# First attention of a fused four-layer network: three softmax products on GpSimd, VectorE's order written out by hand, three copies moved from ScalarE to VectorE

## The chip, the cores and the metric

The kernel runs on 8 cores of one Trainium2 chip. Each core computes half of one of four images, and no core waits for another. The metric is the device time of the slowest core, in microseconds (us). The number to forecast is that time for the changed kernel.

## The reference, cut to what matters

Four small convolutional layers follow one another. Only the first stage of the first layer is touched, a self-attention inside windows of 7 x 7 pixels:

```python
def window_attention(x, wq, wk, wv, wo, go, bo):
    ...
    Qw = to_win(conv(xp, wq))          # (windows, 16 channels, 49 tokens)
    Kw = to_win(conv(xp, wk))
    Vw = to_win(conv(xp, wv))
    attn = jax.nn.softmax(jnp.einsum('bci,bcj->bij', Qw, Kw) * SCALE, axis=-1)
    ow = jnp.einsum('bij,bcj->bci', attn, Vw)
    ...
    return bn(conv(out, wo), go, bo, 1e-05)
x = window_attention(x, wq, wk, wv, wo, go, bo) + x
t = jax.nn.softmax(conv(x, wt, pad=1), axis=1)
x = jax.nn.silu(bn(conv(t, wp), gp, bp, 0.001)) + x
...
```

After it come a gate with a softmax over 8 channels, two depthwise and pointwise convolutions, three residual steps of 3 x 3 convolutions, a layer with a nine-tap attention, and a layer whose activation is a table of quadratics.

## The kernel before

The program has no scheduler. Every engine has its own instruction list, written in the order in which the engine runs it, and semaphores (`S[...]`) are the only links between the lists. An engine that waits for a semaphore holds everything behind it in its list.

The work of one core's first attention is 64 windows. They go in `GROUPS = 4` groups of 16 windows: a group is a tile of 113 partitions (two windows of 49 tokens, one at partition 0 and one at partition 64) by 8 slots by 49 keys, so 392 columns. For each group the steps are:

- TensorE `scores(i)` (L565) multiplies the windows by keys and value weights at once into two PSUM banks. Semaphore `s_mm`.
- VectorE takes the row maximum (L1045, tile `score_rows`) and writes scores minus maximum to the SBUF tile `scores` (L1049). Semaphores `s_max`, `s_sub`.
- ScalarE takes the exponential in place (L1389, `s_exp`), and copies the group's values out of PSUM in four pieces (L1394, `s_v`).
- VectorE sums the rows (L1036), takes the reciprocal (L1058, `s_rec`) and multiplies the group's 392 columns by it (L1060, `p_ready`). This last one is called the product here.
- TensorE `turn_probs(g)` (L577) transposes the probabilities; ScalarE copies the result out (L1400, `probs_turned`, `t_ev`); TensorE `attend(g)` (L594) multiplies by the values into the one bank `ATTEND_BANK`; ScalarE copies that out (L1405, `attended`, `pv_ev`).
- TensorE `project_out` (L618) applies the output weights, and VectorE adds the input and writes `map_a` (L1069). All later stages start from that tile.

TensorE's list is: four times `scores`, then turn 0, attend 0, turn 1, turn 2, attend 1, turn 3, attend 2, the first projection, attend 3, the other three projections. Before a turn stand 2, 2, 6 and 2 matmuls on a tile of zeros (`idle`, L537), whose results nobody reads. VectorE's list comes from one loop over the groups, `for i in range(GROUPS + 1)`, which issues the maximum of group i, the sum of group i-1, the subtraction of group i, then reciprocal and product of group i-1. ScalarE's list comes from a loop over `GROUPS + 2`, which issues exponential and values of group i, the turned copy of i-1 and the attended copy of i-2.

GpSimd has little to do in this stage. Its list is: zero several tiles, six tiny scalings, then

```python
pool.wait_ge(S["in_xp"], 32)
for m in (xp[:, :], x_pairs):
    nc.gpsimd.tensor_scalar(m, m, vcol("bo"), 1.0, ALU.add, ALU.mult).then_inc(S["xb"], 1)
for m in (PA, PB):
    nc.gpsimd.memset(m[:, :, :], 0.0).then_inc(S["zero_maps"], 1)
pool.wait_ge(S["s_mm"], GROUPS)
for m in X + HID:
    nc.gpsimd.memset(m, 0.0).then_inc(S["zero_maps"], 1)
```

`in_xp` counts two DMAs, the fifth and the sixth of SyncE's queue (`x_parity<-xp` and `near_products<-xq`, 392 KB each; `x_pairs` is a view of the tile `near_products`). The two additions (L455) feed L1069 and a later addition, the zeros of `PA` and `PB` (L457) the tiles `map_a` and `map_b`, and the last four memsets (L460) a tile that is first used in the stage after the gate.

Of the kernel before, what the change touches and what calls it, by code (L numbers as in the profile page):

```python
# [22 lines left out]
ALU = mybir.AluOpType  # L23
ACT = mybir.ActivationFunctionType
AX = mybir.AxisListType
# [3 lines left out]
MID, WIN = CH // 2, 7  # L29
# [4 lines left out]
CW = CROWS * HALF  # L34
# [7 lines left out]
TOK = WIN * WIN  # L42
GROUPS = NWIN // 4
SLOTS = 2 * QUARTERS
# [152 lines left out]
def program(nc, d):  # L197
    ctx = ExitStack()
    with ctx:
# [183 lines left out]
        def copies_needed(t):  # L383
# [8 lines left out]
            s_mm s_max s_sub s_exp s_v s_sum s_rec p_ready t_mm t_ev pv_mm pv_ev  # L392
            wo_mm x1_ready wt_mm gt_raw gt_in gt_step gt_sub gt_exp   gt_ready gt_tr gt_ev
# [4 lines left out]
            c1_mm y0_ready bn bn_agg mom tot_mm norm_step sd z_ready y_ready  # L398
# [5 lines left out]
            d2_mm x4_ready pair_f f2_mm sum1 sum2 y_done out_done""".split()  # L404
# [34 lines left out]
        def _(pool):  # L439
# [61 lines left out]
            for u in range(UNITS):  # L501
                pool.wait_ge(S["xh_ready"], u + 1)
                n = unit_width(u)
                nc.gpsimd.tensor_scalar(above[:, u, 0:n], xh[:, u, 0:n], BREAKS[0], None, ALU.is_ge  # L504
                                        ).then_inc(S["above"], 1)
                if u == FIRST_F:
                    pool.wait_ge(S["x4_ready"], 2)
                    nc.gpsimd.tensor_tensor(both[:, :], x4[:, :], x5[:, 0:CW], ALU.add).then_inc(S["sum1"], 1)
                    pool.wait_ge(S["sum1"], 1)
                    nc.gpsimd.tensor_scalar(both[:, :], both[:, :], vcol("f2b"), vcol("quant"), ALU.add, ALU.mult  # L510
                                            ).then_inc(S["sum2"], 1)
# [5 lines left out]
        def _(pe):  # L517
# [88 lines left out]
            def project_out(h, y):  # L606

                pe.wait_ge(S["in_gate"], 16)
                pe.wait_ge(S["pv_ev"], GROUPS // 2 * (y + 1))
# [72 lines left out]
            pe.wait_ge(S["gt_ready"], 1)  # L682
# [327 lines left out]
        def _(dve):  # L1010
# [22 lines left out]

            def row_sums(g):
# [4 lines left out]
            for i in range(GROUPS + 1):  # L1039
                if i < GROUPS:  # L1040
                    bk = SCORE_BANKS[i]
                    sv = psum[0:TALL, bk:bk + 2, 0:4 * KVW].rearrange("p n (s c) -> p n s c", c=KVW)
                    mx = srow[0:TALL, i, 0, :]
                    dve.wait_ge(S["s_mm"], i + 1)
                    nc.vector.tensor_reduce(mx, sv[:, :, :, 0:TOK], AX.X, ALU.max).then_inc(S["s_max"], 1)  # L1045
                    if i >= 1:
                        row_sums(i - 1)
                    dve.wait_ge(S["s_max"], i + 1)
                    nc.vector.tensor_tensor(sx[0:TALL, i, :, 0:TOK].rearrange("p (n s) t -> p n s t", n=2),  # L1049
                                            sv[:, :, :, 0:TOK], mx.rearrange("p (n s) -> p n s", n=2).unsqueeze(3)  # L1050
                                            .to_broadcast([TALL, 2, 4, TOK]), ALU.subtract).then_inc(S["s_sub"], 1)
                if i == GROUPS:
                    row_sums(i - 1)
                if i >= 1:
                    g = i - 1
                    pr = sx[0:TALL, g, :, 0:TOK]
                    dve.wait_ge(S["s_sum"], g + 1)
                    nc.vector.reciprocal(srow[0:TALL, g, 2, :], srow[0:TALL, g, 1, :]).then_inc(S["s_rec"], 1)  # L1058
                    dve.wait_ge(S["s_rec"], g + 1)
                    nc.vector.tensor_tensor(pr, pr, srow[0:TALL, g, 2, :].unsqueeze(2)  # L1060
                                            .to_broadcast([TALL, SLOTS, TOK]), ALU.mult).then_inc(S["p_ready"], 1)
# [5 lines left out]
            for h in range(2):  # L1067
# [24 lines left out]
                                    ).then_inc(S["gt_ready"], 1)  # L1092
# [101 lines left out]
            nc.vector.bn_aggr(norm[:, 0:2], stats[:, :, :].rearrange("p k s -> p (k s)")).then_inc(S["bn_agg"], 1)  # L1194
            dve.wait_ge(S["bn_agg"], 1)
# [152 lines left out]
            dve.wait_ge(S["sum2"], 1)  # L1348
# [4 lines left out]
        def _(act):  # L1353
# [31 lines left out]
            for i in range(GROUPS + 2):  # L1385
                if i < GROUPS:
                    act.wait_ge(S["s_sub"], i + 1)
                    t = sx[0:TALL, i, :, 0:TOK]
                    nc.scalar.activation(t, t, ACT.Exp, scale=MID ** -0.5).then_inc(S["s_exp"], 1)  # L1389
                    bk = SCORE_BANKS[i]  # L1390
                    for h in range(2):
                        svh = psum[64 * h:64 * h + TOK, bk:bk + 2, 0:4 * KVW].rearrange("p n (s c) -> p n s c", c=KVW)
                        for odd in range(2):
                            nc.scalar.copy(vb_sb[64 * odd:64 * odd + TOK, i, :, h, 32 * odd:32 * odd + MID]  # L1394
                                           .rearrange("p (n s) m -> p n s m", n=2),
                                           svh[:, :, odd::2, TOK:KVW]).then_inc(S["s_v"], 1)
                if 1 <= i < GROUPS + 1:
                    g = i - 1
                    act.wait_ge(S["t_mm"], g + 1)
                    nc.scalar.copy(at_sb[:, g].rearrange("p n t -> p (n t)"), psum[:, TURN_BANKS[g % 2], 0:4 * TALL]  # L1400
                                   ).then_inc(S["t_ev"], 1)
                if i >= 2:
                    g2 = i - 2
                    act.wait_ge(S["pv_mm"], g2 + 1)
                    nc.scalar.copy(owv[:, g2 // 2, 4 * (g2 % 2):4 * (g2 % 2) + 4],  # L1405
                                   psum[:, ATTEND_BANK, 0:4 * TOK].rearrange("p (x r c) -> p x r c", x=4, r=WIN)
                                   ).then_inc(S["pv_ev"], 1)
# [372 lines left out]
```

## Time and profile before

| what | value |
|---|---|
| median of 3 runs | 149.09 us (148.68 to 149.44) |
| the profiled execution, its own time | 148.92 us |
| span of its slowest core (core 0), first to last instruction | 146.8 us |
| spans of the eight cores | 145.0 to 146.8 us |
| busy share of the span: TensorE, VectorE, ScalarE, GpSimd | 86%, 59%, 49%, 23% |
| instructions in the slowest core | 3401 |

The time of an execution is taken from outside and is some 2 us longer than the span that the records cover. Busy shares are averages over stages that have different limits. The chain of waits is followed back from the last instruction: each piece of it is either work or a wait for the piece before. Times in a track of one core count from that core's first instruction.

### The profile page before, as it was taken

The numbers are of one execution on the slowest core, as the hardware profiler recorded it, in microseconds if no ns is written. First come the engines' busy times: TensorE is split into PE (matmuls) and PEld (weight loads), VectorE is DVE, ScalarE is ACT, GpSimd is POOL, SyncE is SP. The second block draws the span as 40 slices with busy tenths as digits, with TensorE's granted clock in tenths as the row PEclk, the third lists the DMA queues.
The fourth block names the chain that finished last, engine by engine and source line by source line (L and its number), as shares of the span: only waits on it lengthen the run. The fifth ranks groups of instructions, "written<-read, shape, count | busy, mean of one in ns | idle before, by whom it ended". The sixth has DMA issues, their size and how long they took to land.

```text
span 146.8 us, 3401 instructions; the slowest of 8 cores (145.0 to 146.8 us)
## 1 busy us (share of the span) xinstructions
PE 126.8 (86%) x1423; PEld 68.1 (46%) x1423; DVE 85.9 (59%) x197; ACT 71.6 (49%) x144; POOL 33.5 (23%) x48
## 2 busy tenths in 40 slices
PE   6985898997979699999989599998998897885791
PEld 4554676663334344454458474244354573322240
DVE  5399903349500576859753516835947835777951
ACT  4648830355364798758654457423007209915300
POOL 8619500000000000000016003404544006940300
PEclk9999999999999999999999999999999999999999
DMA  4799930000000000000000000000000000282001
GB/s 120 165 270 294 336 106 4 4 0 4 0 4 0 0 0 0 0 0 4 0 0 4 0 4 0 0 4 0 0 0 0 4 2 0 59 147 71 4 0 55
DMA packets 4510, 6.13 MB, mean 42 GB/s; under 512 B 768, under 2 KB 3344, under 8 KB 4496
## 3 DMA queue, kind: packets, MB, share of 16 engines
q1 hardware_dynamic: 4320, 5.91, 14.8%
q8 instruction: 11, 0.18, 0.5%
q10 hardware_dynamic: 176, 0.02, 0.1%
q14 instruction: 3, 0.02, 0.0%
HBM read 5.52 MB, written 0.40 MB: 40 GB/s over the span
## 4 chain that ended last, share of the span: by engine, by line
PE 57%; DVE 22%; ACT 7%; issue 4%; DMA 4%; SPq 2%; POOL 1%; DVEq 0%; ACTq 0%
PE psum L707 23%; DVE reached L1295 4%; PE psum L525 4%; DVE near_products L1229 3%; PE psum L926 3%; DMA weighted<-scratch 3%; PE psum L786 2%; PE psum L645 2%; PE psum L537 2%; PE psum L531 2%; SPq L431 2%; PE psum L875 2%; DMA qk_weights<-qk 1%; POOL weighted L494 1%; DVE weighted L1265 1%
## 5 line engine op out<-in xcount | busy, mean ns | idle before, releaser
L707 PE MATMUL psum<-keys_and_wv_then_pairs,w_w 128*64 128x392 f32 (+4 forms) x144 | 25.5, 506 | 1.3 <-DVE keys_and_wv_then_pairs L1147 1.1
L707 PEld LDWEIGHTS psum<-keys_and_wv_then_pairs,w_w 128*64 128x64 f32 x144 | 11.6, 135 | 14.5 <-issue 11.6
L926 PE MATMUL psum<-reached,act_tables 128*32 128x392 f16 (+2 forms) x288 | 14.4, 308 | 4.2 <-DVE reached L1295 4.1
L470 POOL COPY map_c<-keys_and_wv_then_pairs 32x392 f32<-32x392 f32 (+1 forms) x8 | 3.0, 371 | 60.3 <-DVE keys_and_wv_then_pairs L1184 59.8
L537 PE MATMUL psum<-idle_zeros 128*128 128x256 bf16 x91 | 14.5, 296 | 1.0 <-DVE table_warmer L1012 1.0
L537 PEld LDWEIGHTS psum<-idle_zeros 128*128 128x128 bf16 x91 | 8.3, 105 | 5.7 <-issue 3.1
L926 PEld LDWEIGHTS psum<-reached,act_tables 128*32 128x32 f16 x288 | 5.8, 95 | 10.8 <-DVE reached L1295 6.8
L707 PE MATMUL psum<-keys_and_wv_then_pairs,w_dw 128*64 128x336 f32 (+2 forms) x48 | 8.6, 506 | 2.2 <-DVE keys_and_wv_then_pairs L1118 1.1
L1540 ACT ACTIVATE argument<-psum,vectors 128x392 f16<-128x392 f32 (+2 forms) x6 | 3.0, 532 | 14.8 <-PE psum L896 8.5
L504 POOL TENSOR_SCALAR above_first_break<-argument 128x392 f16<-128x392 f16 (+2 forms) x6 | 7.0, 1186 | 12.7 <-ACT argument L1540 12.7
L1170 DVE TENSOR_SCALAR keys_and_wv_then_pairs<-psum,vectors 64x392 f32<-64x392 f32 (+5 forms) x15 | 8.2, 548 | 2.3 <-PE psum L707 2.2
L1470 ACT ACTIVATE keys_and_wv_then_pairs<-psum,vectors 64x392 f32<-64x392 f32 (+5 forms) x15 | 7.8, 517 | 2.9 <-PE psum L707 2.7
L1484 ACT ACTIVATE keys_and_wv_then_pairs<-psum 64x392 f32<-64x392 f32 (+5 forms) x15 | 6.5, 435 | 4.4 <-PE psum L707 4.2
L1360 ACT ACT_TABLE_LOAD x5 | 6.4, 1283 | 1.7 <-PEq L1763 1.6
L1295 DVE TENSOR_SCALAR reached<-argument_copies,vectors 128x1568 f16<-128x1568 f16 (+2 forms) x12 | 7.0, 639 | 0.4
L1186 DVE TENSOR_SCALAR keys_and_wv_then_pairs<-psum 64x392 f32<-64x392 f32 (+3 forms) x10 | 5.0, 500 | 3.4 <-PE psum L707 3.3
L707 PEld LDWEIGHTS psum<-keys_and_wv_then_pairs,w_dw 128*64 128x64 f32 x48 | 3.9, 136 | 6.2 <-issue 5.3
L1560 ACT ACTIVATE reached<-weighted,vectors 128x1568 f16<-128x1568 f16 x2 | 3.2, 1606 | 5.0 <-DMA weighted<-scratch 3.8
L1560 ACT ACTIVATE reached<-argument_copies,vectors 128x1568 f16<-128x1568 f16 (+2 forms) x4 | 5.2, 1299 | 0.8 <-DVE argument_copies L1287 0.7
L875 PE MATMUL psum<-weighted,w_c 128*128 128x420 f32 x12 | 5.1, 533 | 0.2 <-POOL weighted L494 0.2
L786 PE MATMUL psum<-keys_and_wv_then_pairs,w_c 128*32 128x112 f32 (+1 forms) x144 | 4.8, 285 | 0.4 <-DVE keys_and_wv_then_pairs L1184 0.4
L1295 DVE TENSOR_SCALAR reached<-weighted,vectors 128x1568 f16<-128x1568 f16 x6 | 4.2, 750 | 1.6 <-DMA weighted<-scratch 1.6
(196 smaller groups left out, 231.2 us busy)
## 6 DMA issues: line engine op xcount, KB each, us to landing
weighted<-scratch SPq DMA_DIRECT2D x8, 98.0 KB, 3.2
w_l<-pack_l SPq DMA_DIRECT2D x1, 576.0 KB, 10.0
w_dw<-pack_dw SPq DMA_DIRECT2D x2, 256.0 KB, 9.4
w_gate<-pack_gate SPq DMA_DIRECT2D x1, 464.0 KB, 8.6
x_windows<-xw SPq DMA_DIRECT2D x2, 196.0 KB, 2.8
x_parity<-xp SPq DMA_DIRECT2D x1, 392.0 KB, 5.5
near_products<-xq SPq DMA_DIRECT2D x1, 392.0 KB, 7.3
w_w<-pack_w SPq DMA_DIRECT2D x2, 192.0 KB, 9.1
```

Source lines behind the costliest of these rows:

```text
L504: nc.gpsimd.tensor_scalar(above[:, u, 0:n], xh[:, u, 0:n], BREAKS[0], None, ALU.is_ge).then_inc(S["above"], 1)
L537: nc.tensor.matmul(psum[:, bk, 0:IDLE], zeros[:, 0:128], zeros[:, :], start=True, stop=True)
L707: mm = nc.tensor.matmul(psum[MAIN[h], bk, 0:n * SIDE], w[:, x, h, :], maps[h][:, span(h, first, n, entries), x:x + SIDE], start=(x == 0 an ...
L786: mm = nc.tensor.matmul(psum[32 * j:32 * j + 32, C1_BANKS[k], 0:nr * HALF], c1_w[:, x, h, 32 * (1 - p):32 * (1 - p) + 32], X[h][:, r:r + n ...
L875: nc.tensor.matmul(psum[:, 6, 0:XW], W["v"], weighted[:, n, :], start=(n == V_ORDER[0]), stop=(n == V_ORDER[-1]), skip_group_check=True).t ...
L926: mm = nc.tensor.matmul(psum[32 * j:32 * j + 32, bk, 0:n], tab[:, coef, s, :], masks[:, u % 2, s, j, 0:n], start=(s == 0), stop=(coef == 0 ...
L1170: op = nc.vector.tensor_scalar(dst, src, bias, 0.0, ALU.add, ALU.max)
L1295: nc.vector.tensor_scalar(masks[:, u % 2, s, :, 0:n], argument_copies(u), vcol(f"t{s}"), None, ALU.is_ge).then_inc(S["mask_set"], 1)
L1360: nc.scalar.activation(warm[:, :], warm[:, :], func)
L1470: op = nc.scalar.activation(dst, src, ACT.Relu, bias=bias)
L1484: op = nc.scalar.activation(dst, src, ACT.Relu if step == STEPS - 1 else ACT.Identity, scale=1.0 / STEPS)
L1560: nc.scalar.activation(masks[:, u % 2, DVE_SETS, :, 0:n], argument_copies(u), ACT.Sign, bias=vcol(f"t{DVE_SETS}")).then_inc(S["sign_set"], 1)
```

## The change

GpSimd multiplies the first three groups by their reciprocals (new L461), behind the zeros of `map_b` and ahead of its last four memsets. VectorE keeps the product of group 3 under a semaphore of its own, `p_last`. VectorE's loop is replaced by a written order in which the subtraction of a group comes ahead of the sum of the group before it. VectorE also copies the last turned group out of PSUM (`t_last`) and the last two attended groups (`pv_dve`); ScalarE copies turned groups 0 to 2 and attended groups 0 and 1, in a written order with group 3's exponential ahead of group 2's values. TensorE's order stays; its waits follow the new semaphores. The other edits merge semaphores (`gt_ready` into `gt_step`, `bn_agg` into `bn`, `sum1` and `sum2` into `out_sums`) with the same order and the same waits.

```diff
@@ gpsimd
             for m in (PA, PB):
                 nc.gpsimd.memset(m[:, :, :], 0.0).then_inc(S["zero_maps"], 1)
+            for g in range(GROUPS - 1):
+                pr = sx[0:TALL, g, :, 0:TOK]
+                pool.wait_ge(S["s_rec"], g + 1)
+                nc.gpsimd.tensor_tensor(pr, pr, srow[0:TALL, g, 2, :].unsqueeze(2)
+                                        .to_broadcast([TALL, SLOTS, TOK]), ALU.mult).then_inc(S["p_ready"], 1)
             pool.wait_ge(S["s_mm"], GROUPS)
@@ tensor
             def turn_probs(g):
-                pe.wait_ge(S["p_ready"], g + 1)
+                if g < GROUPS - 1:
+                    pe.wait_ge(S["p_ready"], g + 1)
+                else:
+                    pe.wait_ge(S["p_last"], 1)
                 if g >= 2:
                     pe.wait_ge(S["t_ev"], g - 1)
...
             def attend(g):
-                pe.wait_ge(S["t_ev"], g + 1)
+                if g < GROUPS - 1:
+                    pe.wait_ge(S["t_ev"], g + 1)
+                else:
+                    pe.wait_ge(S["t_last"], 1)
...
                     pe.wait_ge(S["s_v"], 4 * (g + 1))
-                    pe.wait_ge(S["pv_ev"], g)
+                    pe.wait_ge(S["pv_ev"], min(g, 2))
+                    if g == GROUPS - 1:
+                        pe.wait_ge(S["pv_dve"], 1)
@@ vector
+            maximum(0)
+            shifted(0)
+            maximum(1)
+            shifted(1)
+            row_sums(0)
+            inverse(0)
+            maximum(2)
+            shifted(2)
+            row_sums(1)
+            inverse(1)
+            maximum(3)
+            shifted(3)
+            row_sums(2)
+            inverse(2)
+            row_sums(3)
+            inverse(3)
...
+            nc.vector.tensor_tensor(pr, pr, srow[0:TALL, 3, 2, :].unsqueeze(2)
+                                    .to_broadcast([TALL, SLOTS, TOK]), ALU.mult).then_inc(S["p_last"], 1)
+            dve.wait_ge(S["t_mm"], 4)
+            nc.vector.tensor_copy(at_sb[:, 3].rearrange("p n t -> p (n t)"), psum[:, TURN_BANKS[1], 0:4 * TALL]
+                                  ).then_inc(S["t_last"], 1)
+            attended_out(2)
+            attended_out(3)
@@ scalar
+            exponentials(0)
+            values_out(0)
+            exponentials(1)
+            values_out(1)
+            exponentials(2)
+            turned_out(0)
+            exponentials(3)
+            values_out(2)
+            turned_out(1)
+            attended_out(0)
+            values_out(3)
+            turned_out(2)
+            attended_out(1)
```

`maximum`, `shifted`, `row_sums`, `inverse`, `exponentials`, `values_out`, `turned_out` and `attended_out` hold the same instructions as the loops did.

How the lists stand now. GpSimd, from its two additions on, in the changed kernel (`scores` is the probability tile, `score_rows` holds the reciprocals):

```order
L455 TENSOR_SCALAR x_parity<-x_parity,vectors 128x784 [waits in_xp]
L455 TENSOR_SCALAR near_products<-near_products,vectors 128x784
L457 MEMSET map_a 128x900
L457 MEMSET map_b 128x900
L461 TENSOR_TENSOR scores<-scores,score_rows 113x8x49 [waits s_rec] x3
L465 MEMSET keys_and_wv_then_pairs 128x870 [waits s_mm]
```

The three products are new here; in the kernel before the first of the last four memsets follows the zeros of `map_b`.

ScalarE, from the exponential of group 2 on, in the kernel before:

```order
L1389 ACTIVATE scores<-scores 113x8x49 [waits s_sub]
L1394 COPY values<-psum 49x4x16 x4
L1400 COPY probs_turned<-psum 128x452 [waits t_mm]
L1405 COPY attended<-psum 128x4x7x7 [waits pv_mm]
L1389 ACTIVATE scores<-scores 113x8x49 [waits s_sub]
L1394 COPY values<-psum 49x4x16 x4
L1400 COPY probs_turned<-psum 128x452 [waits t_mm]
L1405 COPY attended<-psum 128x4x7x7 [waits pv_mm]
L1400 COPY probs_turned<-psum 128x452 [waits t_mm]
L1405 COPY attended<-psum 128x4x7x7 [waits pv_mm] x2
```

and the same stretch of the changed kernel:

```order
L1432 ACTIVATE scores<-scores 113x8x49 [waits s_sub]
L1445 COPY probs_turned<-psum 128x452 [waits t_mm]
L1432 ACTIVATE scores<-scores 113x8x49 [waits s_sub]
L1439 COPY values<-psum 49x4x16 x4
L1445 COPY probs_turned<-psum 128x452 [waits t_mm]
L1450 COPY attended<-psum 128x4x7x7 [waits pv_mm]
L1439 COPY values<-psum 49x4x16 x4
L1445 COPY probs_turned<-psum 128x452 [waits t_mm]
L1450 COPY attended<-psum 128x4x7x7 [waits pv_mm]
```

The copy of turned group 0 now stands behind the exponential of group 2 instead of ahead of it, and directly ahead of the exponential of group 3; the last turned copy and the last two attended copies have left this list.

## Rows read from the trace of the kernel before

**Rows 1.** Spans and mean granted TensorE clock of three of the eight cores.

```profile
core 0: 146.8 us, clock 1.000
...
core 2: 146.6 us, clock 1.000
...
core 7: 146.3 us, clock 1.000
```

**Rows 2.** Chain that ended last, core 0: start us, us, what.

```profile
16.34 0.58 DVE scores L1060
...
22.15 1.17 DVE map_a L1069 x2
```

**Rows 3.** Timeline of VectorE, core 0: start, length, line, operation, tiles.

```profile
9.02 0.57 DVE L1045 TENSOR_REDUCE score_rows<-psum 113x8 f32<-113x392 f32 x1
9.62 0.57 DVE L1049 TENSOR_TENSOR scores<-psum,score_rows 113x392 f32<-113x392 f32 x1
...
11.80 0.19 DVE L1058 RECIPROCAL score_rows<-score_rows 113x8 f32<-113x8 f32 x1
```

**Rows 4.** Timeline of TensorE, core 0, from the first turn to the last attend.

```profile
13.15 0.55 PE L577 MATMUL psum<-ident_sb,scores 113*128 113x113 f32 x4
14.32 0.67 PE L594 MATMUL psum<-probs_turned,values 113*64 113x49 f32 x16 [0.62 <-ACT probs_turned L1400]
14.93 0.39 PE L537 MATMUL psum<-idle_zeros 128*128 128x256 bf16 x2
15.16 0.55 PE L577 MATMUL psum<-ident_sb,scores 113*128 113x113 f32 x4
15.55 0.82 PE L537 MATMUL psum<-idle_zeros 128*128 128x256 bf16 x6
16.96 0.60 PE L577 MATMUL psum<-ident_sb,scores 113*128 113x113 f32 x4 [0.60 <-DVE scores L1060]
17.50 0.67 PE L594 MATMUL psum<-probs_turned,values 113*64 113x49 f32 x16
18.10 0.39 PE L537 MATMUL psum<-idle_zeros 128*128 128x256 bf16 x2
18.43 0.61 PE L577 MATMUL psum<-ident_sb,scores 113*128 113x113 f32 x4
...
20.17 0.67 PE L594 MATMUL psum<-probs_turned,values 113*64 113x49 f32 x16
```

**Rows 5.** Timeline of GpSimd, core 0.

```profile
10.42 0.92 POOL L455 TENSOR_SCALAR x_parity<-x_parity,vectors 128x784 f32<-128x784 f32 x1 [4.14 <-DMA near_products<-xq]
...
12.97 0.85 POOL L457 MEMSET map_b<- 128x900 f32 x1
13.76 3.03 POOL L460 MEMSET keys_and_wv_then_pairs<- 128x870 f32 x4
...
123.29 1.02 POOL L508 TENSOR_TENSOR layer_sums<-layer_out,layer_input 128x392 f32<-128x392 f32 x1
...
136.30 1.34 POOL L514 TENSOR_TENSOR ffn_act<-ffn_act 128x392 f32<-128x392 f32 x1 [6.32 <-DVE ffn_act L1319]
```

**Rows 6.** Timeline of GpSimd, core 2.

```profile
12.09 0.85 POOL L457 MEMSET map_b<- 128x900 f32 x1
```

**Rows 7.** Timeline of core 7, all engines.

```profile
12.30 1.13 DVE L1060 TENSOR_TENSOR scores<-scores,score_rows 113x392 f32<-113x392 f32 x1
...
13.75 0.85 POOL L457 MEMSET map_b<- 128x900 f32 x1
```

**Rows 8.** Timeline of ScalarE, core 0.

```profile
15.75 0.54 ACT L1400 COPY probs_turned<-psum 128x452 f32<-128x452 f32 x1 [0.26 <-PE psum L577]
16.18 0.34 ACT L1405 COPY attended<-psum 128x196 f32<-128x196 f32 x1
16.40 0.55 ACT L1389 ACTIVATE scores<-scores 113x392 f32<-113x392 f32 x1
16.83 0.89 ACT L1394 COPY values<-psum 49x64 f32<-49x64 f32 x4
```

More of the change, by code:

```diff
@@ L403, in program @@
             h_mm xh_ready scr0 scr1 rep_in0 rep_in1 rep_mm rep_act rep_dve mask_set sign_set above a_mm t1_ready b_mm t3_ready c_mm f_ready
-            d2_mm x4_ready pair_f f2_mm sum1 sum2 y_done out_done""".split()
+            d2_mm x4_ready pair_f f2_mm out_sums y_done out_done""".split()
         S = {n: sem(n) for n in names + ["in_" + pk for pk in PACKS]}
@@ L608, in project_out @@
                 pe.wait_ge(S["in_gate"], 16)
-                pe.wait_ge(S["pv_ev"], GROUPS // 2 * (y + 1))
+                pe.wait_ge(S["pv_ev"], 2)
+                if y == 1:
+                    pe.wait_ge(S["pv_dve"], 2)
                 if y == 0:
@@ L681, in _ @@
             idle(4, 0)
-            pe.wait_ge(S["gt_ready"], 1)
+            pe.wait_ge(S["gt_step"], 4)
             for n in range(2):
@@ L1031, in _, with maximum, shifted @@
                                           ).then_inc(S["kv_dve"], 1)
+            def maximum(i):
+                bk = SCORE_BANKS[i]
+                sv = psum[0:TALL, bk:bk + 2, 0:4 * KVW].rearrange("p n (s c) -> p n s c", c=KVW)
+                dve.wait_ge(S["s_mm"], i + 1)
+                nc.vector.tensor_reduce(srow[0:TALL, i, 0, :], sv[:, :, :, 0:TOK], AX.X, ALU.max).then_inc(S["s_max"], 1)
+            def shifted(i):
+                bk = SCORE_BANKS[i]
+                sv = psum[0:TALL, bk:bk + 2, 0:4 * KVW].rearrange("p n (s c) -> p n s c", c=KVW)
+                mx = srow[0:TALL, i, 0, :]
+                dve.wait_ge(S["s_max"], i + 1)
+                nc.vector.tensor_tensor(sx[0:TALL, i, :, 0:TOK].rearrange("p (n s) t -> p n s t", n=2),
+                                        sv[:, :, :, 0:TOK], mx.rearrange("p (n s) -> p n s", n=2).unsqueeze(3)
+                                        .to_broadcast([TALL, 2, 4, TOK]), ALU.subtract).then_inc(S["s_sub"], 1)
             def row_sums(g):
@@ L1037, in row_sums @@
                                         ).then_inc(S["s_sum"], 1)
[L1039 to L1061, printed above, removed]
@@ new lines, in inverse, with attended_out @@
+            def inverse(g):
+                dve.wait_ge(S["s_sum"], g + 1)
+                nc.vector.reciprocal(srow[0:TALL, g, 2, :], srow[0:TALL, g, 1, :]).then_inc(S["s_rec"], 1)
+            def attended_out(g):
+                dve.wait_ge(S["pv_mm"], g + 1)
+                nc.vector.tensor_copy(ow[:, :].rearrange("p (y r x c) -> p y x r c", y=2, r=WIN, x=8)
+                                      [:, g // 2, 4 * (g % 2):4 * (g % 2) + 4],
+                                      psum[:, ATTEND_BANK, 0:4 * TOK].rearrange("p (x r c) -> p x r c", x=4, r=WIN)
+                                      ).then_inc(S["pv_dve"], 1)
@@ L1384, in _ @@
             owv = ow[:, :].rearrange("p (y r x c) -> p y x r c", y=2, r=WIN, x=8)
[L1385 to L1407, printed above, removed]
@@ new lines, in exponentials, with values_out @@
+            def exponentials(i):
+                act.wait_ge(S["s_sub"], i + 1)
+                t = sx[0:TALL, i, :, 0:TOK]
+                nc.scalar.activation(t, t, ACT.Exp, scale=MID ** -0.5).then_inc(S["s_exp"], 1)
+            def values_out(i):
+                bk = SCORE_BANKS[i]
+                for h in range(2):
+                    svh = psum[64 * h:64 * h + TOK, bk:bk + 2, 0:4 * KVW].rearrange("p n (s c) -> p n s c", c=KVW)
+                    for odd in range(2):
+                        nc.scalar.copy(vb_sb[64 * odd:64 * odd + TOK, i, :, h, 32 * odd:32 * odd + MID]
+                                       .rearrange("p (n s) m -> p n s m", n=2),
+                                       svh[:, :, odd::2, TOK:KVW]).then_inc(S["s_v"], 1)
@@ new lines, in turned_out, with attended_out @@
+            def turned_out(g):
+                act.wait_ge(S["t_mm"], g + 1)
+                nc.scalar.copy(at_sb[:, g].rearrange("p n t -> p (n t)"), psum[:, TURN_BANKS[g % 2], 0:4 * TALL]
+                               ).then_inc(S["t_ev"], 1)
+            def attended_out(g):
+                act.wait_ge(S["pv_mm"], g + 1)
+                nc.scalar.copy(owv[:, g // 2, 4 * (g % 2):4 * (g % 2) + 4],
+                               psum[:, ATTEND_BANK, 0:4 * TOK].rearrange("p (x r c) -> p x r c", x=4, r=WIN)
+                               ).then_inc(S["pv_ev"], 1)
```

22 lines of the change are left out of this document (12 added, 10 removed).

## The prediction

> **What bounds the kernel now.** I read the spans of the cores first: they lie within 1.8 us of each other and the granted clock is 1.000 [rows 1], so every core counts and the clock explains nothing. The chain of waits of core 0 then shows the stage of the change: from the first maximum at 9.02 to the tile `map_a` at 22.15 it runs through VectorE's four groups, up to a product of 0.58 us for each, and then through TensorE [rows 2, 3]. Nothing later stands beside this stage (all later work starts from `map_a`), so a delay of `map_a` goes to the end in full, and so does a gain.
>
> Next, TensorE's timeline [rows 4]. Its first turn starts at 13.15 and its last attend at 20.17, 7.02 us later. I split that into work and waiting, since the change alters only the waiting. Steps from one start to the next, where TensorE did not wait for another engine: turn to attend through ScalarE's copy 1.17 (13.15 to 14.32), attend 0 with its step to the idle matmuls 0.61, two idle matmuls 0.23, turn 1 0.39, six idle matmuls 0.66 (0.23 and four more at 0.107, from 0.82 less 0.39 for four), turn 2 0.54, attend 1 0.60, two idle 0.22, and turn 3, attend 2, projection 1.74 (18.43 to 20.17). The sum is 6.16 us. The other 0.86 us is waiting for VectorE's products: 0.75 before turn 2 (15.55 + 0.66 = 16.21 against 16.96) and 0.11 before turn 3 (18.32 against 18.43). That 0.86 us is all that faster products can give this stretch on core 0.
>
> Last, GpSimd's timeline [rows 5]. It sat idle 4.14 us for the DMA of `near_products`, started its two additions at 10.42 and had its list free for the next instruction at 13.76. That is later than the first turn needs it, and it is what decides here.
>
> **The change, part by part, core 0.**
>
> *GpSimd's first product.* In the new list it stands behind the additions and the zeros of `map_b`, so it starts at 13.76; its reciprocal is ready long before. To bound its length: GpSimd's 392-column product-like sum of two SBUF tiles took 1.02 us at 123.29 and 1.34 us at 136.30; from below, its one-input form over 784 columns took 0.92, so half of it, 0.46, would be a floor [rows 5]. I take 1.02, the same size and two inputs. The Trainium skill (GPSIMD Engine Reference, section 3.1) has a two-input fp32 operation of 2048 columns at 4497 ns; scaled to 392 columns that is an estimate of 0.86 us, by which the sum below would be 0.16 smaller. With 0.05 for the semaphore (about what lies between a product's end and the turn: 16.34 + 0.57 = 16.91 to 16.96) turn 0 starts at 13.76 + 1.02 + 0.05 = 14.83, not 13.15: **+1.68 us**.
>
> *TensorE's waiting.* With GpSimd's second and third product following each other (15.8 and 16.9 at the latest), turn 1 at 14.83 + 2.01 = 16.84 and turn 2 at 17.89 find them ready, and VectorE's own product of group 3 must be there at 19.25. It is: group 3's exponential follows the first turned copy (15.42 + 0.43 = 15.85, ends 16.4), sum, reciprocal and product take 0.6 + 0.23 + 0.58, so 17.8. All waiting goes: **-0.86 us**. The last attend starts at 14.83 + 6.16 = 20.99 instead of 20.17.
>
> *ScalarE's order.* Its first turned copy now stands ahead of group 3's exponential, so that exponential waits for GpSimd too. Behind it [rows 8]: values of group 2 0.91, the copy of turned group 1 when turn 1 is done (16.84 + 0.58 = 17.42), then steps 0.43, 0.22 to 0.24 (attended 0), 0.91 (values 3), 0.43 (turned 2) and 0.34 (attended 1): the last ends at 19.77, and attend 2 wants it at 14.83 + 4.96 = 19.79. No cost, but no slack either: anything that lengthens ScalarE here adds to the sum in full.
>
> *VectorE's three copies.* They leave the end of ScalarE's list, which was idle between them. The copy of 452 columns from PSUM is not in the trace; VectorE's 392 columns from PSUM took 0.57 [rows 3], so about 0.63; from turn 3's end (19.85) it runs to 20.5. The attended copy of group 2 (0.34 on ScalarE, taken as 0.35) can start when attend 2 ends, 20.46, and ends at 20.84; attend 3 wants it at 20.99. The last attended copy takes ScalarE's place one for one. I cost all three at nothing; what hides them is the projection between attend 2 and 3, with 0.15 us to spare, and if VectorE's copies were 0.3 longer than ScalarE's it would cost 0.15 to 0.3.
>
> *VectorE's written order and its three missing products* cost nothing and give nothing on core 0: their use is the 0.86 already counted. GpSimd's last four memsets (3.03 us) move from 13.76 to about 16.8 to 19.9; their tile is first used after the gate, over 10 us later. The merged semaphores keep their order and cost nothing.
>
> Sum, core 0: +1.68 - 0.86 = **+0.82 us**, span 146.8 to 147.6.
>
> **The other cores.** The landing of that DMA differs between cores, and with it the time at which GpSimd is free: 12.09 + 0.79 = 12.88 on core 2, 13.75 + 0.78 = 14.53 on core 7 [rows 6, 7], the earliest and the latest of eight; the first maximum differs too (9.02 to 9.65). By the same rule the last attend comes later by (free + 1.07) - (first maximum + 4.13) - 0.86. Core 7, maximum at 9.29: GpSimd makes it 15.60. Before, its first product on VectorE took 1.13 us instead of 0.57, while GpSimd's second addition ran [rows 7], and its stretch from first turn (13.48) to last attend (20.80) was 7.32; so 15.60 + 6.16 - 20.80 = +0.96, span 146.3 to 147.3. The 0.56 us that this product lost is gone after the change, since VectorE no longer multiplies two SBUF tiles while GpSimd's additions run. Such a lock is what the Trainium skill states (SBUF — State Buffer, section Who interferes with whom); the trace agrees, and by that rule GpSimd's products have nothing to fear here from VectorE, whose maxima, sums and subtractions read one SBUF tile at most. Core 2 gains: 12.88 + 1.07 - 13.55 - 0.86 = -0.46, cut to about -0.3 or -0.4 by the chain below. The slowest core decides, and it is one of those with a late DMA: 147.6 here.
>
> So this execution would go from 148.92 to 149.7. The median of the three runs stands 0.17 above it, which gives 149.9. I predict **149.8 us**, about 0.5% over the median before. A measurement of this kernel can tell some 0.5% (0.75 us) from no change, and the forecast lies on that border.
>
> **The rivals.**
>
> 1. *GpSimd is early enough* (the other side: not slower). Where the DMA lands early, the 1.68 shrinks and the 0.86 stays. The point of decision is free = first maximum + 3.92 (12.94 on core 0). Five of the eight cores already lie at or below it in this execution. The gain has a floor: VectorE reaches group 3's subtraction at 14.26 (steps of 0.60 where a result is awaited, 0.48 where not [rows 3]), its end at 14.83 releases ScalarE's exponential, and 0.43 + 0.91 + 0.43 + 0.22 + 0.91 + 0.43 + 0.34 behind it put attend 2 at 18.56, against 18.97 before: -0.4 at best. If in most executions the cores that end last have an early DMA, the time is 148.7 to 149.3. Against it: with eight cores, the chance that none is late is small, and the two latest here would end 0.7 us behind the others.
> 2. *GpSimd's product is dearer*: it reads a broadcast operand, which no GpSimd row here does, with steps of 49 in 64. At 1.34 us the first turn comes 0.32 later; with 1.6 us it would be 0.6 later. Time 150.1 to 150.6.
> 3. *The clock falls.* TensorE would now have nothing from about 13.3 to 14.8, 1.5 us, where its longest wait before at 1.000 was about 1.2 us. No row shows the lower level in this stretch; if it came, the 6.16 us with 4.9 us of matmul would lengthen by up to that, 152 to 155. The Trainium skill (TensorE: Matmul & The Clock Gate, Part 1) says that the clock is gated by how busy TensorE has been; this trace shows 1.000 through all its waits.
> 4. *Something else opens up*, such as a later stage that had waited for the same transfers; I find none.
>
> **How the numbers follow.** Forecast (late cores delayed by 0.5 to 1.1): 0.60. Rival 1: 0.22. Rival 2: 0.12. Rival 3: 0.03. Rival 4: 0.03. The forecast's own spread, with a product between 0.67 and 1.22 us and the DMA's luck of the day, is 149.4 to 150.2. The range takes in rival 1 down to 148.8 and rival 2 up to 150.6. Slower by over 0.5%: half of the forecast's 0.60 and a little more, 0.35, with all of rivals 2 and 3, 0.50. Faster by over 0.5% would need 0.75 us, which is beyond the floor of rival 1; it is left to rival 4 and to my having a step wrong: 0.10. Within 0.5%: 0.40.
>
> **What would show it.** Right: on the slowest core the first turn starts one GpSimd product (about 1.0 us) after the zeros of `map_b`, at 14.5 to 15.6, and TensorE runs to the last attend in about 6.2 us with no wait for a product; the start of `map_a` spreads by over 1 us between cores, later where the DMA of `near_products` landed later; ScalarE's idle time before the first turned copy ends with the turn, not with VectorE. Wrong: a first turn near 13.2 on the slowest core (rival 1), a GpSimd product of 1.3 us or more (rival 2), a granted clock under 1 between 13 and 22 us (rival 3), waits of attend 3 for VectorE's copies (their cost is not nothing), or a `map_a` that is late while the end is not.

## The result, and the profile after

The changed kernel takes 150.67 us (median of 16 runs, 149.19 to 152.21) against 148.87 us for the kernel before it (median of 16). The ratio is 1.0102, with a 95% interval of 1.0076 to 1.0127: slower by 1.0%, about 1.5 us. (The ratio leaves out executions in which a whole die was longer at a lower clock: two of the kernel before, near 162 us, and five of the changed kernel, which show only the falls of the clock told of below, on two to four cores, and are in the counts below.) The profiled execution took 150.11 us, its slowest core 148.0 us.

First the cores of the changed kernel: span and mean granted clock.

```profile
core 0: 145.7 us, clock 1.000
core 1: 144.7 us, clock 0.999
core 2: 145.5 us, clock 0.999
core 3: 146.7 us, clock 1.000
core 4: 148.0 us, clock 0.976
```

The three that are left out stand at 144.7 to 146.6 us with a clock of 0.999 or more. Core 4 alone is 1.3 us behind the next one, and it is the only one with a low clock; the three cores in [rows 1] stood at 1.000, and the lowest of the other five was core 3 at 0.996, which was at the lower level in the last 1.2 us of its span only. So the first reading is that most of the loss is in one core and in the clock. The chain of waits of core 4 (start us, us, what) says where it begins:

```profile
3.05 6.95 DMA near_products<-xq
...
12.69 0.79 POOL map_b L457
13.48 0.83 POOL scores L461
14.31 0.04 issue
14.35 0.83 PE psum L585 x4
15.18 0.02 issue
15.20 0.55 ACT probs_turned L1445
15.75 0.04 issue
15.79 1.10 PE psum L607 x16
...
18.18 1.28 PE psum L542 x6
...
25.21 1.17 DVE map_a L1112 x2
```

Before, this chain ran through VectorE's products [rows 2]. Now it goes from the landing of the DMA through GpSimd's additions and zeros to its first product, 0.83 us, and only then to TensorE. The landing of a transfer that the products don't need has become the start of the attention's second half. Then look at the lengths on TensorE: the attend of group 0 is 1.10 us for 16 matmuls, where [rows 4] has 0.67.

The busy times in stretches of 2 us show the same in the clock. Columns: stretch, its length, busy time and instructions of TensorE, its weight loads, VectorE, ScalarE and GpSimd, granted clock, DMA share, GB/s. Core 4:

```profile
12.00:14.00 2.00, 1.43 (x10) 0.68 (x10) 1.93 (x6) 1.83 (x6) 2.00 (x3) 1.00 0.96 306
14.00:16.00 2.00, 1.02 (x8) 0.68 (x10) 1.53 (x4) 0.80 (x2) 1.42 (x3) 0.65 1.03 305
16.00:18.00 2.00, 2.00 (x23) 1.81 (x22) 1.33 (x3) 0.88 (x5) 2.00 (x4) 0.50 1.00 323
18.00:20.00 2.00, 2.00 (x11) 1.55 (x9) 0.00 (x0) 1.48 (x6) 1.49 (x3) 0.50 0.63 232
20.00:22.00 2.00, 2.00 (x26) 1.56 (x24) 0.00 (x0) 0.87 (x2) 0.00 (x0) 0.64 0.10 32
22.00:24.00 2.00, 1.97 (x57) 1.64 (x60) 1.04 (x3) 0.00 (x0) 0.00 (x0) 1.00 0.00 0
```

The same columns in stretches of 0.2 us show the two edges:

```profile
14.40:14.60 0.20, 0.20 (x3) 0.20 (x3) 0.20 (x1) 0.00 (x0) 0.20 (x1) 1.00 0.91 305
14.60:14.80 0.20, 0.20 (x4) 0.20 (x2) 0.20 (x1) 0.00 (x0) 0.20 (x1) 0.51 1.27 325
...
21.40:21.60 0.20, 0.20 (x3) 0.20 (x2) 0.00 (x0) 0.20 (x1) 0.00 (x0) 0.92 0.07 23
```

The clock falls from 2.4 to 1.2 GHz at 14.6 us, inside the first turn and right behind a wait of 0.87 us for GpSimd's product. It stays there while TensorE works without a pause from 16 us on, and comes back at 21.4 us. The busy time does not tell by itself which core falls: from 14 to 16 us core 4 was busy for 1.02 us, most of it already at half speed, and core 3, which kept its clock, for 0.60 us. In the kernel before core 0 was busy there for 1.68 us. TensorE's timeline of core 3, which kept its clock, is what the change does by itself:

```profile
13.31 0.39 PE L542 MATMUL psum<-idle_zeros 128*128 128x256 bf16 x2
15.06 0.60 PE L585 MATMUL psum<-ident_sb,scores 113*128 113x113 f32 x4 [1.36 <-POOL scores L461]
...
18.17 0.55 PE L585 MATMUL psum<-ident_sb,scores 113*128 113x113 f32 x4
...
19.49 0.55 PE L585 MATMUL psum<-ident_sb,scores 113*128 113x113 f32 x4
20.21 0.67 PE L607 MATMUL psum<-probs_turned,values 113*64 113x49 f32 x16 [0.17 <-ACT attended L1450]
20.82 0.60 PE L633 MATMUL psum<-attended,w_gate 128*32 128x112 f32 x16
21.43 0.67 PE L607 MATMUL psum<-probs_turned,values 113*64 113x49 f32 x16
```

Turns 2 and 3 no longer wait for a product. The first turn waits 1.36 us for GpSimd, and attend 2 waits 0.17 us for ScalarE's second attended copy. The stretch from the first turn (15.06) to the last attend (21.43) is 6.37 us, against 7.02 in [rows 4]. VectorE's part of the last copies, on core 3:

```profile
20.08 0.63 DVE L1101 COPY probs_turned<-psum 128x452 f32<-128x452 f32 x1 [1.97 <-PE psum L585]
...
20.92 0.36 DVE L1075 COPY attended<-psum 128x196 f32<-128x196 f32 x1 [0.21 <-PE psum L607]
```

Measured from the first maximum to the start of `map_a`, the stage takes 13.13 us on seven cores before the change and 13.48 on core 7. After it: 13.38, 12.80, 12.95, 14.01, 16.03, 13.09, 12.81 and 13.29 us on cores 0 to 7. Two kinds of loss are on top of a small gain: the landing of the DMA spreads the clean cores over 1.2 us, and core 4 stands out by the clock. Its 3.06 us at `map_a` (25.21 against 22.15 on core 0 before) are: first maximum 0.16 later, first turn 1.04 later behind that, 0.65 saved in the stretch, 2.50 lost in it to the clock (8.87 against 6.37 us), and 0.01.

The end gets back half of this. Start of the last sum, kernel before on core 0 and changed kernel on core 4:

```profile
143.59 0.63 DVE L1349 SCALAR_TENSOR_TENSOR y_out<-psum,vectors,layer_sums 128x392 f32<-128x392 f32 x1 [1.41 <-PE psum L965]
```

```profile
145.04 0.63 DVE L1392 SCALAR_TENSOR_TENSOR y_out<-psum,vectors,layer_sums 128x392 f32<-128x392 f32 x1 [1.41 <-PE psum L980]
```

From `map_a` to there it is 121.44 us on the one and 119.83 on the other; over all cores of these two executions 119.8 to 121.4. Most of the spread arises behind 126 us, where a core sends its activations to memory and back, since from `map_a` to the first read of that round trip it is 104.1 to 104.4 us on fifteen of the sixteen cores and 105.0 on one. The profile before had its slowest core at the upper end. Nothing ties the shorter end to the change: the mean over the cores is 120.8 us before and 120.2 after, but over the profiled executions of all twelve kernels it lies between 120.1 and 121.2, the highest with the changed kernel's products moved ahead, one of the lowest in the kernel before with idle matmuls added.

The spans and clocks of all 16 executions of the changed kernel bear the first reading out. Of 128 core runs, 89 have a mean clock over 0.995 and a median span of 145.7 us; 13 lie at 0.98 to 0.992, with 147.3 us; 26 lie under 0.98, with 148.5 us. 14 of the 16 executions have at least one core under 0.98, and the slowest core is one under 0.992 in 15 (in the last it ties with a core at 1.000). The first and the last group differ by 2.8 us in their median span, close to the 2.50 us that core 4 lost in the attention. The kept trace has one core of the lowest group; where the others fell is not recorded.

### The profile page after: what moved, and what is told of

Read it like the earlier page. It is cut to its first block, busy times and chain, and to the rows that moved or that the text cites. A ratio compares the mean times of both kernels' runs of the same rounds, so it can differ in the third digit from the quotient of the medians.

```text
span 148.0 us, 3402 instructions; the slowest of 8 cores (144.7 to 148.0 us)
## 1 busy us (share of the span) xinstructions
PE 129.1 (87%) x1423; PEld 70.1 (47%) x1423; DVE 85.8 (58%) x197; ACT 70.6 (48%) x141; POOL 36.0 (24%) x51
## 4 chain that ended last, share of the span: by engine, by line
PE 56%; DVE 19%; ACT 8%; DMA 5%; issue 4%; POOL 4%; SPq 1%; DVEq 0%; ACTq 0%
PE psum L722 23%; DVE reached L1338 6%; DMA near_products<-xq 5%; PE psum L530 4%; PE psum L941 3%; DVE near_products L1272 3%; PE psum L607 2%; PE psum L801 2%; PE psum L542 2%; PE psum L660 2%; PE psum L585 2%; PE psum L890 2%; POOL weighted L499 1%; DVE weighted L1308 1%; PE psum L980 1%
## 5 line engine op out<-in xcount | busy, mean ns | idle before, releaser
L542 PE MATMUL psum<-idle_zeros 128*128 128x256 bf16 x91 | 15.5, 310 | 1.0 <-DVE table_warmer L1027 1.0
L570 PE MATMUL psum<-keys_and_wv_then_pairs,x_windows 128*64 128x260 f32 x32 | 4.0, 386 | 1.3 <-ACT values L1439 1.2
L801 PEld LDWEIGHTS psum<-keys_and_wv_then_pairs,w_c 128*32 128x32 f32 x144 | 4.3, 108 | 1.5 <-issue 0.8
```

The lines of the kernel that those rows point to most:

```text
L542: nc.tensor.matmul(psum[:, bk, 0:IDLE], zeros[:, 0:128], zeros[:, :], start=True, stop=True)
L801: mm = nc.tensor.matmul(psum[32 * j:32 * j + 32, C1_BANKS[k], 0:nr * HALF], c1_w[:, x, h, 32 * (1 - p):32 * (1 - p) + 32], X[h][:, r:r + n ...
```

## The experiments

Ratios are to the kernel before, run beside each version on the same chip. Three chips were used, A, B and C, on which its medians were 149.74, 148.93 and 149.06 us; the chip of the changed kernel's own row is not recorded, and the changed kernel was not run again on A, B or C. "Falls" counts core runs with a mean clock of 0.98 to 0.992 and, behind the slash, under 0.98.

| kernel | chip | ratio, 95% interval | falls, of core runs | first maximum to `map_a`, clean cores |
|---|---|---|---|---|
| before | A, B, C | 1 | 19/0 of 232, 3/0 of 248, 6/0 of 176 | 13.13 |
| changed | not recorded | 1.0102 (1.0076 to 1.0127) | 13/26 of 128 | 12.80 to 14.01 |
| changed, 12 idle matmuls ahead of turn 0 | A | 1.0013 (0.9994 to 1.0033) | 6/0 of 96 | 13.5 |
| changed, 8 idle matmuls ahead of scores 3 | B | 1.0053 (1.0020 to 1.0085) | 14/0 of 64 | 12.80 to 14.13 |
| changed, products ahead of the DMA wait | A | 0.9986 (0.9961 to 1.0011) | 15/0 of 96 | 12.80 |
| the same, copies back on ScalarE | B | 0.9992 (0.9973 to 1.0012) | 4/0 of 96 | 12.76 |
| products ahead, 8 idle ahead of scores 3 | B | 0.9960 (0.9939 to 0.9981) | 0/0 of 96 | 12.80 |
| products ahead, copies back, 8 idle | C | 0.9970 (0.9949 to 0.9992) | 1/0 of 96 | 12.77 |
| changed, product 0 back on VectorE | C | 1.0005 (0.9983 to 1.0027) | 0/0 of 96 | 13.45 (one core 13.97) |
| before, no idle matmuls | A | 1.0135 (1.0089 to 1.0182) | 9/39 of 48 | none clean (14.01 to 15.99) |
| before, turn 0 waits for the zeros of `map_b` | A | 1.0037 (1.0014 to 1.0060) | 15/5 of 96 | 13.14 to 14.09 |
| before, 8 idle ahead of scores 3 | B | 0.9974 (0.9957 to 0.9991) | 2/0 of 96 | 13.14 |

Two cautions for the falls. The kernel before has more of them on chip A than on B or C, so small differences in them between chips say little. And a fall counts wherever it lies. Of the seven core runs between 0.98 and 0.992 that kept a trace, four fell in the attention, and three at 134 to 139 us, behind the waits for the round trip through memory: core 3 of the version with the products ahead, core 0 of the one that waits for the zeros, and core 6 of the one with 8 idle matmuls in the changed kernel. The last of these, in the columns used above:

```profile
136.00:138.00 2.00, 2.00 (x21) 0.56 (x17) 1.70 (x4) 1.21 (x1) 0.58 (x1) 0.50 0.03 8
```

So the first count mixes two stages. All core runs under 0.98 that kept a trace, core 4 of the changed kernel and seven of the kernel without idle matmuls, fell in the attention.

Theory A, formed from the trace after: the loss is mostly TensorE's clock, which falls because TensorE has too little to do while it waits for GpSimd's first product. Theory B: the late first turn is the loss, and the clock is incidental.

**Keep TensorE busy in the new wait.**

```diff
-TURN_IDLE = [2, 2, 6, 2]
+TURN_IDLE = [12, 2, 6, 2]
```

> The changed kernel with 12 idle matmuls ahead of turn 0 instead of 2, so that TensorE works on zeros while it waits for GpSimd's first product. Theory A (the long wait before turn 0 makes TensorE's clock fall on some cores, and those cores set the time): the granted clock stays at 0.99 or more on all cores, no core has a first-turn-to-last-attend stretch over 6.5 us, and the time falls to 149.0 (148.7 to 149.4), ratio to the kernel before 0.999 to 1.003. Theory B (the late first turn alone costs the time, the clock is incidental): the clock may change, the time stays at 150.2 to 150.7.

Measured: 149.99 against 149.74 us, ratio 1.0013 (0.9994 to 1.0033), no core run of 96 under 0.98. Core 0 of its profile:

```profile
12.92 1.49 PE L542 MATMUL psum<-idle_zeros 128*128 128x256 bf16 x12
14.24 0.55 PE L585 MATMUL psum<-ident_sb,scores 113*128 113x113 f32 x4
```

This is the clearest run. The idle matmuls made the first turn late on every core: it starts 5.22 us after the first maximum even where GpSimd was done long before, against 4.13 in the kernel before. From the first maximum, `map_a` starts 0.4 us later than in the kernel before on all cores but core 5, where it is 2.7 us. Still most of the loss of the changed kernel went. Theory B falls. The time is over the 148.7 to 149.4 us that I expected, but the kernel before takes 149.74 on this chip; the ratio lies where A has it. A was not right in full: core 5, with the latest DMA, still waited 0.73 us behind the idle matmuls and its clock fell to 0.987 for the span.

**Take the idle matmuls away from the kernel before**, where GpSimd has no part in it.

```diff
-TURN_IDLE = [2, 2, 6, 2]
+TURN_IDLE = [0, 0, 0, 0]
```

> The kernel before without its 12 idle matmuls ahead of the four turns; nothing else changes and no order or semaphore moves. Theory A: with TensorE doing less in this stretch the granted clock falls on several cores (0.97 to 0.98 for the span), and the time rises by 1 to 2.5 us, ratio 1.005 to 1.017. Theory B: the clock does not depend on them, ratio 0.999 to 1.001.

Measured: 1.0135, with a fallen clock on all 48 core runs. Turn 1, turn 2 and attend 1 on core 4 of its profile:

```profile
15.54 0.60 PE L577 MATMUL psum<-ident_sb,scores 113*128 113x113 f32 x4 [0.16 <-DVE scores L1060]
17.66 1.01 PE L577 MATMUL psum<-ident_sb,scores 113*128 113x113 f32 x4 [1.52 <-DVE scores L1060]
18.61 1.10 PE L594 MATMUL psum<-probs_turned,values 113*64 113x49 f32 x16
```

Turn 2 waits 1.52 us for VectorE; it and the attend behind it take 1.01 and 1.10 us, where [rows 4] has 0.60 and 0.67. The 1.000 in [rows 1] was bought by twelve matmuls on zeros. That is the fact that the prediction lacked.

**The wait without the product.** The kernel before, and turn 0 also waits for GpSimd's zeros of `map_b`:

```diff
                 pe.wait_ge(S["p_ready"], g + 1)
+                if g == 0:
+                    pe.wait_ge(S["zero_maps"], 2)
```

> The kernel before with one wait more: TensorE's turn 0 also waits for GpSimd's zeros of map_b, the instruction behind which the changed kernel puts its first product. GpSimd computes nothing for the attention. Theory A: the first turn starts at about the end of those zeros (12.9 to 14.5), a little earlier than in the changed kernel; the clock falls on some core in about half of the executions or more, and the time is 149.5 to 151, ratio 1.004 to 1.013. Theory B: the late turn costs about what its delay is on the slowest core, 0.3 to 0.9 us, with the clock at 1.000: 149.1 to 149.8.

Measured: 1.0037 (1.0014 to 1.0060), 5 core runs under 0.98 and 15 more under 0.992; 4 of 12 executions have one under 0.98. It lies under A's half of the executions. The added time, 0.45 us, would fit B, and the ratio lies just under A's 1.004. On its profile's core 4 the first turn waited 0.84 us, the clock fell, and the stretch to the last attend took 7.62 us against 7.05 on the clean cores; there the first turn came up to 0.94 later than in the kernel before. So a late first turn makes `map_a` late by itself in this kernel, and it brings the clock down less often than in the changed one. Why less often is not shown.

**Fill another gap of the changed kernel.**

```diff
                 if i == 3:
+                    idle(8, 3)
                     pe.wait_ge(S["s_sub"], 1)
```

> The changed kernel with 8 idle matmuls in another gap, ahead of the last scores, where TensorE waits 1.15 us in both kernels; the new wait before turn 0 stays open. Theory A1 (what counts is how much TensorE does in the whole stretch of some us, not the one new wait): the clock holds as with 12 idle matmuls before turn 0, at most a few cores under 0.992, ratio 0.999 to 1.004. Theory A2 (the one long wait makes the clock fall whatever stands ahead of it): one or two cores in eight stay at 0.97 to 0.98 in most executions, ratio 1.008 to 1.012.

Measured: 1.0053, in between. No core run is under 0.98 any more, yet 14 of 64 lie between 0.98 and 0.992; of the two of them in its profile, core 6 fell near the end and core 4 in the attention. On core 4 of its profile TensorE waited 1.06 us for the product and was at half speed from about 16.5 to 20. That is half as long as on core 4 of the changed kernel. Core 1 waited longer, 1.47 us, and kept its clock. Work ahead of the wait shortened the falls and did not prevent them all. Neither A1 nor A2 holds alone.

**GpSimd's products ahead of its DMA wait**: the loop over L461 stands ahead of `pool.wait_ge(S["in_xp"], 32)`, nothing else changes.

> The changed kernel with GpSimd's three products moved ahead of its wait for the DMA and of its two additions. Theory A and B alike: the first turn starts about 3.95 us after the first maximum (12.95 on a core with its maximum at 9.0) on every core, whatever the DMA does, the spread of the start of map_a between cores shrinks to that of the first maximum, and the time is 148.4 (148.1 to 148.7), ratio 0.995 to 0.999. Rival C (GpSimd's products themselves are what costs, by lock or length): still 150 or more. The clock should stay at 0.99 or more, since TensorE waits no longer than in the kernel before.

Measured: the first turn 4.13 us after the first maximum on all eight cores, `map_a` at 12.79 to 12.82, ratio 0.9986 (0.9961 to 1.0011). On core 4 of its profile GpSimd's first product starts right behind its reciprocal:

```profile
12.36 0.20 DVE L1071 RECIPROCAL score_rows<-score_rows 113x8 f32<-113x8 f32 x1
...
12.48 1.10 PE L570 MATMUL psum<-keys_and_wv_then_pairs,x_windows 128*64 128x260 f32 x8 [1.16 <-ACT values L1439]
12.65 0.85 POOL L456 TENSOR_TENSOR scores<-scores,score_rows 113x392 f32<-113x392 f32 x1 [5.65 <-DVE score_rows L1071]
```

Rival C falls: products on GpSimd are cheap where they can start in time. The 0.33 us of the stage arrived. The time is 0.2 us shorter, which its interval does not tell from nothing; 15 of 96 core runs had a short fall, which I had not expected, and the one read, core 3 at 0.988, lies from 134 to 138 us, outside this stage. My 3.95 us for the first turn was 0.18 short: the turn there waits for the last scores and the two idle matmuls, not for the product.

**One product back on VectorE.** Group 0's product behind its reciprocal on VectorE, groups 1 and 2 on GpSimd.

```diff
-            for g in range(GROUPS - 1):
+            for g in range(1, GROUPS - 1):
...
             inverse(0)
+            pr = sx[0:TALL, 0, :, 0:TOK]
+            dve.wait_ge(S["s_rec"], 1)
+            nc.vector.tensor_tensor(pr, pr, srow[0:TALL, 0, 2, :].unsqueeze(2)
+                                    .to_broadcast([TALL, SLOTS, TOK]), ALU.mult).then_inc(S["p_first"], 1)
             maximum(2)
```

Turn 0 waits for `p_first`, and turns 1 and 2 for one `p_ready` less.

> The changed kernel with one of its edits undone: the product of group 0 is VectorE's again, groups 1 and 2 stay with GpSimd behind the DMA. Theory (of the three products only the first one is too late; the others are wanted 2 and 3 us later): the first turn returns to 4.13 us after the first maximum on every core, the stretch to the last attend takes 6.4 to 6.8 us, map_a starts 12.7 to 13.0 after the first maximum, the clock stays at 0.98 or more as in the kernel before, ratio 0.997 to 1.001. Rival (every product behind the DMA costs): the stretch grows where the DMA is late, ratio over 1.003.

Measured: ratio 1.0005, the clock held in all 96 core runs, and the first turn was back at 4.13. So the first product is the one whose place did the harm to the clock. But the stretch behind it took 7.33 us on most cores, not 6.4 to 6.8, and `map_a` came at 13.45. That part of my theory was wrong. On ScalarE of core 4:

```profile
14.61 0.54 ACT L1438 ACTIVATE scores<-scores 113x392 f32<-113x392 f32 x1 [0.45 <-DVE scores L1062]
15.17 0.54 ACT L1451 COPY probs_turned<-psum 128x452 f32<-128x452 f32 x1
```

The first turned copy stands behind group 2's exponential, and that one now waits for a VectorE that has a product more to do. The written ScalarE order fits only a VectorE without it. On core 3 `map_a` came at 13.97: there VectorE's product of group 0 ran beside GpSimd's second addition (11.95 to 12.87) and took 1.07 us.

```profile
12.21 1.07 DVE L1090 TENSOR_TENSOR scores<-scores,score_rows 113x392 f32<-113x392 f32 x1
```

**The three copies back on ScalarE**, with the products ahead of the DMA wait.

> GpSimd's products ahead of its DMA wait, and the three late copies back on ScalarE. Theory (VectorE's copies cost about nothing: 0.63 and 0.36 us against 0.54 and 0.34 on ScalarE): from first maximum to the start of map_a 12.80 us as with the copies on VectorE, or 0.1 to 0.3 more where ScalarE's order binds attend 2 or 3; the time within 0.3 us of that kernel, ratio 0.997 to 1.002. Rival (moving the copies is what gains): the stretch returns to 13.1 and the ratio to 1.000 or more.

Measured: 12.76 us from first maximum to `map_a` instead of 12.80, ratio 0.9992 (0.9973 to 1.0012). Moving them was worth nothing, if anything 0.04 us the wrong way.

**The combinations.** Products ahead of the DMA wait and eight idle matmuls ahead of the last scores:

> GpSimd's products ahead of its DMA wait, and 8 idle matmuls ahead of the last scores. Theory: the stretch from first maximum to map_a stays at 12.80 on all cores and the clock holds at 1.000 in the attention on all cores, so that the time is 0.2 to 0.6 us under that of the kernel before: ratio 0.995 to 0.999. Rival (the idle matmuls delay the scores or change nothing in the clock): ratio as without them, 0.997 to 1.001, or worse.

Measured: 148.22 against 148.93 us, ratio 0.9960 (0.9939 to 0.9981), no fall in 96 core runs. This version is faster than the kernel before, and by the ratios than the changed one. With the copies back on ScalarE as well:

> GpSimd's products ahead of its DMA wait, the three late copies back on ScalarE, and 8 idle matmuls ahead of the last scores. Theory (the copies are worth nothing either way, the idle matmuls keep the clock): from first maximum to map_a 12.76 us on every core, no core under 0.992, ratio to the kernel before 0.995 to 0.998, the same as with the copies on VectorE. Rival (the copies on VectorE matter once the clock holds): ratio 0.998 or more.

Measured, on another chip: 0.9970 (0.9949 to 0.9992), 12.77 us: the same within the intervals. And the eight idle matmuls alone, in the kernel before:

> The kernel before with 8 idle matmuls ahead of the last scores. In the kernel before, 19 of 232 core runs have a mean clock between 0.98 and 0.992, and such a core is the slowest one in 15 of 29 executions. Theory: those falls lie in the same stretch and most of them go, ratio 0.996 to 0.999. Rival (they lie elsewhere, or do not depend on this gap): ratio 0.999 to 1.001.

Measured: 0.9974 (0.9957 to 0.9991), 13.14 us as ever. On that chip the kernel before had few falls (3 of 248), so they explain little of the gain. Among the core runs over 0.995 alone the median span went from 146.3 to 145.9 us, with the stage unchanged. What the idle matmuls give there stays open, and with it how much of the 0.9960 above is owed to the clock.

## Why the prediction was right or wrong

- **Direction: right, but not for the reason given. Size: about half.** I forecast 149.8 us, 0.5% over the median before; measured were 1.0% by the ratio and 150.67 us by the median, 0.07 us above the upper end of the range. The late cores that were to bring the loss exist, but in the profiled execution those that kept their clock end at 146.7 us at the latest, no later than before. That the sign came out right is in part luck.
- **The likeliest cause was the wrong one.** The forecast was a late first turn on the slowest core with the clock at 1.000. What sets the time in 15 of 16 executions is a core whose clock fell. The step that failed is rival 3, "The clock falls", with a chance of 0.03. I argued from the trace that the clock had stood at 1.000 through all waits, the longest about 1.2 us, and took that as a margin. In its place the runs showed a clock that fell behind a wait of 0.87 us and cost 2.50 us on the path of core 4; 26 of 128 core runs are under 0.98. I had written down the idle matmuls and didn't ask what they are for; without them the kernel before loses its clock on every core. The rule that I named there, from the Trainium skill (TensorE: Matmul & The Clock Gate, Part 1), is that the clock follows how busy TensorE has been; the runs agree with it, since taking the idle matmuls away brought falls on 48 of 48 core runs and filling the new wait left none under 0.98 of 96.
- **Its price was too high.** "By up to 4.9 us, 152 to 155": core 4 lost 2.50 us, since the clock was back at 21.4 us, before the stretch ended at 23.22, and only the matmuls up to then ran at half speed.
- **Where GpSimd becomes free, and that it decides: right.** The DMA's landing sets the first turn on all cores but core 6, where GpSimd was free in time. Core 3: 13.35 + 0.79 + 0.02 + 0.85 + 0.05 = 15.06, as recorded.
- **GpSimd's product: 0.85 us, not 1.02.** The row of equal size was too long by 0.17. The estimate of 0.86 that I worked out from a figure of the Trainium skill (GPSIMD Engine Reference, section 3.1) was nearer; the trace shows 0.85 on all cores.
- **TensorE's waiting: right in kind, 0.21 too generous.** 6.37 us instead of 6.16 on clean cores. Both waits for products went. Of the difference, 0.17 is attend 2's wait for ScalarE's second attended copy: the place where I had found "no slack".
- **VectorE's three copies at nothing: right.** 0.63 and 0.36 us, hidden by the projection, as forecast; putting them back on ScalarE changed 0.04 us.
- **The lock between VectorE and GpSimd: no product took 1.13 us again in the changed kernel.** Group 3's product, the only VectorE instruction with two tiles in SBUF left here, took 0.57 to 0.62 us. With group 0's product back on VectorE one took 1.07 us beside GpSimd's addition.
- **The floor of an early GpSimd: right.** -0.3 to -0.4 forecast, -0.33 measured, on cores 1 and 6 of the changed kernel and on all eight with the products moved ahead.
- **The sum against the slowest core was on weaker ground than it looked.** I carried core 0's delay at `map_a` to the end in full. It arrives in full at the round trip through memory near the end, but from `map_a` to the last sum the cores differ by up to 1.7 us, twice the +0.82 of the sum. The clean cores of the changed kernel end no later than those before: the late first turn alone (core 3, 0.88 us later by the first maximum) reached 146.7 us, under the 146.8 of before.

## What to carry to other kernels

Before work is moved to an engine that looks idle, read what stands ahead of it in that engine's list: here a wait for a transfer that the work has nothing to do with cost more than the faster stage gave, and moving three instructions ahead of it turned a 1.0% loss into no measurable loss. Where a kernel holds its clock with matmuls on zeros, a full clock in the profile is no margin: price every new wait by the clock too, and try the kernel without those matmuls to see how much hangs on them. With eight cores the slowest one counts, so an event that strikes one core run in five was in 14 of 16 executions.

## What the runs showed that I had not expected

- Which core falls is not set by the length of its wait alone. In one execution core 3 waited 1.36 us before turn 0 and kept 2.4 GHz, core 4 waited 0.87 us and fell. The runs don't tell why; they give only frequencies, over the whole span: 39 of 128 core runs in the changed kernel, 48 of 48 without idle matmuls, none of 96 with the products first and eight idle matmuls.
- Once down, the clock stayed at 1.2 GHz for 6.8 us on core 4 (14.6 to 21.4), although TensorE was busy for all of 16 to 22 us. On the path it cost 2.50 us.
